# A two-layer attention, feed-forward and routing kernel: value products regrouped, a projection put ahead of each out-projection, and tail steps reordered

## The edit

The wide group's value products were done in four runs: key tiles 0-1 at the step of tile 3, 2 at tile 4, 3-4 at tile 5, 5-7 at tile 6. They are now done in three: 0-1 at tile 3, none at tile 4, 2-4 at tile 5, 5-7 at tile 6. At the steps of tiles 0 and 2, where one out-projection and two projections stand, the order on TensorE is now project, out, project, where it was out, project, project. In the tail of each attention some normalization steps of ScalarE and VectorE come in another order.

```diff
--- before.py
+++ after.py
@@ -293,7 +293,10 @@
         q, part = e // 4, e % 4
         if not 0 <= q < self.n // 4 or (q % 2 == 0 and part % 2):
             return None, ()
-        return q, (range(0, 2), range(2, 3), range(3, 5), range(5, 8))[part] if q % 2 else (part, part + 1)
+        if q % 2 == 0:
+            return q, (part, part + 1)
+        tiles = (range(0, 2), (), range(2, 5), range(5, 8))[part]
+        return (q, tiles) if tiles else (None, ())
 
     def outed(self, s):
         for late in (7, 9):
@@ -553,9 +556,11 @@
                 scores(s)
             if 1 in turns:
                 turn(e, 1)
+            for pj in self.projected(s)[:1]:
+                project(*pj)
             if (q := self.outed(s)) is not None:
                 out(q)
-            for pj in self.projected(s):
+            for pj in self.projected(s)[1:]:
                 project(*pj)
             q, tiles = self.values_due(s)
             for k in tiles:
@@ -630,18 +635,18 @@
         norm, G = self.norm, self.group
         if -4 <= late < 0:
             norm.square(act, G, range(late + 4, late + 5))
+        if late == 1:
+            norm.square(act, G + 1, range(0, 2))
         if late == 2:
-            norm.square(act, G + 1)
-        if late == 3:
+            norm.square(act, G + 1, range(2, LANES))
             norm.root(act, G)
             norm.root(act, G + 1)
             norm.square(act, G + 2)
-        if late == 4:
             norm.root(act, G + 2)
+        if late == 6:
+            norm.round(act, G)
             if self.ffn is not None:
                 self.core.nc.scalar.activation(norm.first_use[:], self.core.ones_row[:, 0:1], ACT.Silu)
-        if late == 6:
-            norm.round(act, G)
 
 
 
@@ -720,14 +725,14 @@
         norm, G = self.norm, self.group
         if late == 0:
             norm.variance(dve, G)
-        for g in {-5: (0,), 2: (1, 2)}.get(late, ()):
+        if late == 2:
+            norm.variance(dve, G + 1)
+        for g in {-5: (0,), 1: (1,), 2: (2,)}.get(late, ()):
             wait(dve, self.dve_moved, self.emptied[self.fill["out", self.n // 4 - 4 + g]][1])
             norm.stats(dve, G + g)
         if late == 3:
             norm.scale(dve, G)
-            norm.variance(dve, G + 1)
             norm.scale(dve, G + 1)
-        if late == 4:
             norm.variance(dve, G + 2)
             norm.scale(dve, G + 2)
         if late == 6 and G // 4 < 3:
```

## What the kernel has to compute

```python
x = x + attn0(layernorm(x), W_qkv, W_out)          # 32 query heads of 64, ALiBi, causal
x = x + (silu(n @ wg.T) * (n @ wu.T)) @ wd.T       # n = layernorm(x)
x = x + attn1(layernorm(x), Wq, Wk, Wv, Wo, bo)    # 16 heads of 64, causal
x = x + moe(layernorm(x), gate_w, w1, b1, w2, b2)  # top 2 of 8 experts

def attn(n):                                       # both layers, per head
    q, k, v = n @ Wq, n @ Wk, n @ Wv
    s = q @ k.T / 8 (+ slope * rel), causal
    return concat(softmax(s) @ v) @ Wo
```

## Baseline

| | |
|---|---|
| time, median of 3 runs | 1454.29 us (1450.84 to 1455.58) |
| profiled execution: its time, its span | 1454.91 us, 1453.1 us |
| PE (matmul) busy | 1408.4 us, 97% |
| PEld (weight load) busy | 969.9 us, 67% |
| DVE (VectorE) busy | 1125.5 us, 77% |
| ACT (ScalarE) busy | 1080.8 us, 74% |
| POOL (GpSimd) busy | 636.6 us, 44% |
| granted PE clock | 0.993 |
| value products, L528 on PE | 433.8 us, 2304 records |
| turns, L511 on PE, into TP and PJ | 305.1 and 193.0 us |

### Profiler output for the unedited kernel

One profiled execution on the slowest core, in us unless ns is written; L12 is line 12 of the kernel. 1 busy time (PEld: TensorE's weight loads), 2 busy tenths in 40 slices (PEclk: granted clock), 3 DMA queues, 4 the chain that ended last, 5 costly groups with the idle time before them and its releaser, 6 DMA issues. The chain is left out here.

```text
span 1453.1 us, 39320 instructions
## 1 busy us (share of the span) xinstructions
PE 1408.4 (97%) x14538; PEld 969.9 (67%) x14538; DVE 1125.5 (77%) x3001; ACT 1080.8 (74%) x2623; POOL 636.6 (44%) x924
## 2 busy tenths in 40 slices
PE   8999999999999999999999999898999999999997
PEld 7666766766766766766766766576667667667665
DVE  6777887877877877877877878567778778778784
ACT  5877777777777777777777777567777777777774
POOL 2444444444444544544544544443444444444442
PEclk9999999999999999999999999999999999999998
DMA  2000000000000000000000000100000000000001
GB/s 55 21 2 7 7 2 7 7 2 7 8 2 7 7 2 7 8 2 7 7 2 7 5 2 2 28 0 5 2 7 7 2 7 7 2 7 4 2 2 30
DMA packets 19581, 11.05 MB, mean 8 GB/s; under 512 B 7864, under 2 KB 19136, under 8 KB 19392
## 3 DMA queue, kind: packets, MB, share of 16 engines
q1 hardware_dynamic: 19392, 8.53, 2.2%
HBM read 7.48 MB, written 1.05 MB: 6 GB/s over the span
## 5 line engine op out<-in xcount | busy, mean ns | idle before, releaser
L407 POOL TENSOR_SCALAR a_prob<-a_prob,a_recip 128x128 f32<-128x128 f32 (+7 forms) x768 | 564.4, 747 | 716.9 <-DVE a_recip L686 716.9
L588 ACT ACTIVATE a_prob<-a_prob,a_neg_max 128x128 f32<-128x128 f32 (+7 forms) x768 | 595.1, 775 | 141.9 <-DVE a_neg_max L666 135.6
L666 DVE CUSTOM_DVE_ANT_0 a_prob<-scores,att_rel 128x128 f32<-128x128 f32 (+7 forms) x768 | 549.8, 753 | 121.1 <-PE scores L484 120.8
L528 PE MATMUL O<-a_PT,att_V 128*64 128x512 f32 (+3 forms) x2304 | 433.8, 498 | 0.0
L511 PEld LDWEIGHTS TP<-ident,a_prob 64*128 64x128 f32 x4040 | 245.8, 138 | 135.9 <-issue 127.8
L511 PE MATMUL TP<-ident,a_prob 64*128 64x64 f32 x4040 | 305.1, 229 | 1.0 <-POOL a_prob L407 0.7
L484 PE MATMUL scores<-a_Kh,a_Qh 64*128 64x512 f32 (+3 forms) x1152 | 287.3, 393 | 4.6 <-DVE a_Ql L654 2.8
L484 PE MATMUL scores<-a_Kl,a_Qh 64*128 64x512 f32 (+3 forms) x1152 | 256.8, 345 | 0.0
L597 ACT ACTIVATE a_PT<-TP 128x128 f32<-128x128 f32 (+3 forms) x382 | 186.7, 489 | 88.7 <-PE TP L511 49.0
L484 PE MATMUL scores<-a_Kh,a_Ql 64*128 64x512 f32 (+3 forms) x1152 | 251.9, 344 | 0.0
L528 PEld LDWEIGHTS O<-a_PT,att_V 128*64 128x64 f32 x2304 | 140.3, 136 | 161.2 <-issue 114.4
(11 more groups left out here) (125 smaller groups left out, 1597.2 us busy)
## 6 DMA issues: line engine op xcount, KB each, us to landing
x<-L_attn_inputs SPq DMA_DIRECT2D x4, 256.0 KB, 4.9
att_raw<-L_attn_W_qkv SPq DMA_DIRECT2D x16, 64.0 KB, 2.0
att_raw<-L_attn_W_qkv SPq DMA_DIRECT2D x32, 32.0 KB, 2.0
att_w_o<-L_attn_W_out SPq DMA_DIRECT2D x16, 64.0 KB, 1.8
out<-x SPq DMA_DIRECT2D x1, 1024.0 KB, 5.1
a_wv<-L_attn_W_qkv SPq DMA_DIRECT2D x1, 512.0 KB, 6.2
a_wv<-L_attn_Wv SPq DMA_DIRECT2D x1, 512.0 KB, 3.7
att_raw<-L_attn_Wq SPq DMA_DIRECT2D x8, 64.0 KB, 2.0
```

The source lines that it names most:

```text
L407: nc.gpsimd.tensor_scalar(p, p, self.recip[:, h, e % 4:e % 4 + 1], 0.0, ALU.mult, ALU.add)\
L528: mm = nc.tensor.matmul(core.O[h * D:(h + 1) * D, lo:512], self.V[:, b * QT + k, j * D:(j + 1) * D], self.PT[g][:, h, k, lo:512], start=(k ...
L588: nc.scalar.activation(p[:, 0:nk], p[:, 0:nk], ACT.Exp, bias=self.neg_max[:, h, e % 4:e % 4 + 1], scale=-1.0, accum_out=self.row_sum[:, h, ...
L666: nc.vector.tensor_tensor_reduce(out=self.prob[h][s % 4][:, 0:nk], in0=core.S[h][:, 0:nk], in1=self.rel[:, SEQ - nk:SEQ], scale=-slope / 8 ...
```

## On the chip

The kernel now needs 1.3% more time.

The changed kernel takes 1472.83 us (median, 1472.01 to 1472.97) against 1454.88 before (four runs of each): the ratio is 1.0128, 95% interval 1.0109 to 1.0147, slower by 17.95 us.

A forecast was written before the change was run, and what follows sets the result against it. TensorE, busy 97% of the span, was taken to bound the loop, with VectorE's maximum right under it between tiles 4 and 5. The sum was 1454 + 41 - 16 - 2, about 1477 us, range 1446 to 1497.

The forecast's parts named there:

- the second head's scores of tile 5 already waited for VectorE: Between tiles 4 and 5: scores start 0.06 us after VectorE's maximum, so removing the 1.08 us value product leaves TensorE idle.
- the third key tile beside tile 5: In the run beside tile 5: it adds 0.86 us on the path, 41 us over 48 units.
- Its rival: At tile 5: late start not the maximum's wait, saved start-up (10 us) a true gain; about 1427 us; faster given 0.22.
- the projection ahead of the out-projection: At a unit's out-projections: a projection ahead covers the wait for ScalarE to empty the bank, 16 us back.
- the switch: At the out-projections: an extra change between kinds of matmul takes off something, not sized, from the gain there.
- a hidden part: At the other out-projection of a unit: as much again as the 9.1 us wait, hidden in modelled ends.
- the tails: In the attention tails: the new order may give 2 us, mostly off the path.

## Afterwards

### Why the prediction was right, and where its sum was off

The main cause of the loss is the place of one value product of the wide group. Beside tile 4 it cost nothing, because TensorE had to wait there anyway for VectorE's maximum of tile 4; beside tile 5 it costs its full time. With the values put back into four runs, and all else as changed, the kernel takes 1430.0 us against 1472.8: the regrouping alone is worth 42.8 us on the wrong side. The other two parts are gains: that kernel, which has them without the regrouping, is 24.8 us faster than the one before.

- The prediction held that the second head's scores of tile 5 already waited for VectorE, as they started 0.06 us behind its maximum, so that a hole there would fill with idle time. This was right. The trace after has 24.0 us of TensorE waiting for that maximum in 49 waits, where before it had 1.7 us in 3, and from VectorE's first maximum of tile 4 to the second head's scores of tile 5 it takes 1.63 us before and after alike. The 0.06 us stand in all 48 units of both traces.
- It priced the third key tile beside tile 5 at 1.94 - 1.08 = 0.86 us a unit, 41 us over 48 units. The run grew from 1.94 to 2.79 us, 0.85; a settled unit (one past the first two of its layer) takes 0.88 us less with the four runs put back, and the whole kernel 42.8 us. The hole is in 46 units, since the first of each layer has no wide group before it; 46 times 0.88 is 40.5 us.
- Its rival, that the late start was no wait for the maximum and the dropped run a true gain (1427 us), is out. With a key tile moved from beside tile 3 into the hole beside tile 4, and still three beside tile 5, the kernel takes 1438.4 us, 34.4 less than the changed one: the long run costs its own length and no more, and the hole is what costs.
- It gave the projection ahead of the out-projection 16 us: 9.1 us of shown waits and about as much hidden, less something for the switch. With the out-projection put first again the kernel takes 1484.0 us, 11.1 us more than the changed one, and a settled unit 28.18 us against 27.87. The sign was right, and a hidden part is there: the two loops are 12.7 us longer, while the waits that show as idle grew by 7.7. It is smaller than the share given to it, and no run shows a price for the extra change between kinds of matmul.
- The term of the sum that was mis-sized is the tails, "2 us, mostly off the path". They give 7.6 us when put back alone, and in the trace the tail of layer 0 shrank by 5.85 us and the end by 3.0. Behind the last value products of an attention nothing else is left for TensorE, so what is still open of the chain square, root, scale, normalize is the path itself. Before, TensorE waited 1.88 us for the normalized tiles, and then 2.03 us for the last copy of the value products, which stood on ScalarE behind the load of the table for the next function; and its clock fell, so that the work behind the waits ran slow. The change starts the squares and roots earlier and moves the table load behind that copy; after it, both waits are gone. Which of the two moves gives more was not tested.

So the sum was 1454 + 41 - 16 - 2 = 1477, and the measured terms, each undone alone, are 42.8, 11.1 and 7.6. They don't add up to the 18.0 us measured (42.8 - 11.1 - 7.6 = 24.1). Part of that is seen: in the changed kernel's trace the clock is at 0.50 in two stretches where the traces with the out-projection first and with four runs have it higher. One, in the first unit of layer 1, made a step 0.9 us longer. The other lasts 10.2 us near the end, where those two traces have 3.4 us of it: from the last maximum to the end it takes 36.50 us against 34.8 and 34.6, all with the same tails. These 2.6 us are in each of the three differences: without them the terms are 40.2, 13.7 and 10.2, and 40.2 - 13.7 - 10.2 + 2.6 = 18.9. The two gains together, 13.7 + 10.2 = 23.9, then also come near the 24.8 us that they give without the regrouping. It is one profiled execution of each, and the kernel before has a 10.2 us stretch of its own near the end, so this account is likely, not shown.

That the forecast came within 5 us is in part luck: the 6 to 8 us by which the tails were given too little were partly made up by the out-projection's order, given 2 to 5 us too much, and by the slow stretches, for which the sum had no term.

### What to carry to other kernels

Work that looks like a cost on the busiest engine may stand in the shadow of another engine's latency: before it is moved, compare the start of what follows with the end of what that needs, and if the two are a few hundredths of a microsecond apart in unit after unit (here 0.06 us in all 48), the slot is free and what leaves it pays its full price elsewhere, even where no idle time shows. Fewer and longer runs are a gain only if no slot is left empty by them. The order in a tail is worth a chain of its own in the sum, since no other work covers it and the clock may drop, as it did here, while TensorE waits.

### What the runs showed of the hardware

In the middle tail of the kernel before, TensorE's clock falls, and the loss outlasts the wait. It stood at 1.00 while TensorE sat idle (921.4 to 923.3 us), at 0.76 over the next 2.7 us, with 0.67 us of work in them, and at 0.50, the lower of its two levels (1.2 of 2.4 GHz), from 926 to 930.4, though TensorE was working then: the out-projection took 2.08 us, against 1.16 in the changed kernel. In the changed kernel a fall shows in layer 1's first unit, where tile 5's scores were spread to nearly twice their spacing (columns: window, us, busy us of PE, PEld, DVE, ACT and POOL with instructions, granted PE clock, DMA share, GB/s):

```profile
1004.00:1008.00 4.00, 3.31 (x28) 2.08 (x27) 3.24 (x12) 3.64 (x11) 0.93 (x2) 1.00 0.02 4
1008.00:1012.50 4.50, 4.23 (x41) 3.85 (x39) 2.99 (x8) 2.61 (x7) 2.50 (x4) 0.63 0.01 2
1012.50:1017.00 4.50, 4.46 (x47) 3.69 (x46) 4.34 (x12) 3.72 (x8) 1.73 (x3) 0.99 0.01 2
```

The 0.5 us holes of the other units bring no such fall: on both sides of this stretch the loops run at 1.00.

```profile
16.00:1009.00 993.00, 965.01 (x9795) 669.71 (x9792) 758.50 (x2020) 727.74 (x1773) 436.25 (x639) 1.00 0.02 6
1013.00:1456.00 443.00, 433.51 (x4598) 297.29 (x4597) 342.37 (x919) 329.48 (x806) 195.78 (x274) 1.00 0.02 5
```

Near the end every trace has a slow stretch. In the changed kernel TensorE was busy for 9.1 of 10.2 us of it:

```profile
1456.30:1466.50 10.20, 9.10 (x45) 8.70 (x44) 4.72 (x19) 3.19 (x7) 0.00 (x0) 0.50 0.23 67
```

With the out-projection first it lasts 3.4 us:

```profile
1474.00:1477.40 3.40, 3.40 (x18) 3.40 (x18) 2.51 (x9) 0.86 (x2) 0.00 (x0) 0.50 0.02 5
```

Why it is longer in one than in the other the traces do not show.

ScalarE's table load stood as an instruction of its own between the last root and the copy that TensorE waited for, here in the kernel before (start us, duration us, instruction; idle time before it and its releaser in brackets):

```profile
923.71 0.21 ACT L170 ACTIVATE norm_std<-norm_var 128x4 f32<-128x4 f32 x1 [0.46 <-DVE norm_var L131]
923.93 1.28 ACT L642 ACT_TABLE_LOAD   x1
925.23 0.20 ACT L642 ACTIVATE norm_first_use<-ones_row 1x1 f32<-1x1 f32 x1
925.33 0.57 ACT L622 ACTIVATE a_o_sb<-O 128x512 f32<-128x512 f32 x1
```

The load took 1.28 us, and the next activation began 0.02 us behind it. The Trainium skill, "ScalarE: Activation LUTs", section "What ACT_TABLE_LOAD costs", gives 1283 ns for the load, with which this agrees, and about 1380 ns for a drain beside it, which these rows do not show.
